# Query parts of the first group straight from SBUF to the score rows, and two scans behind the first maxima

### What is the reference?

```python
def _gla_scan(q, k, v, log_gate):        # 16 heads, 8 key and 16 value features each
    ...
    def step(state, inp):
        qq, kk, vv, gg = inp
        state = state * gg[..., None] + kk[..., :, None] * vv[..., None, :]
        out = jnp.einsum('bhd,bhde->bhe', qq, state)
        return (state, out)

def _L0_xattn_ref(decoder_input, encoder_output, W_q, W_k, W_v, W_o, b_o):
    ...
    Q = (decoder_input @ W_q).reshape(B, Sd, HEADS, HEAD_DIM)     # 16 heads of 16
    K = (encoder_output @ W_k).reshape(B, Se, HEADS, HEAD_DIM)
    V = (encoder_output @ W_v).reshape(B, Se, HEADS, HEAD_DIM)
    scores = jnp.einsum('bqhd,bkhd->bhqk', Q, K) / jnp.sqrt(jnp.float32(HEAD_DIM))
    attn = jax.nn.softmax(scores, axis=-1)
    out = jnp.einsum('bhqk,bkhd->bqhd', attn, V).reshape(B, Sd, E)
    return out @ W_o + b_o

x = _layernorm(x + _L0_attn_ref(x, ...))
x = _layernorm(x + _L0_xattn_ref(x, ctx_1024, ...))
x = _layernorm(x + _L0_ffn_ref(x, ...))
```

### Which lines change?

The columns of the key and query weights are ordered by group of four heads (group, feature, head) instead of half of eight heads (half, feature, head), and the HBM buffers have the group ahead of the feature. With that, one group of a part lies on 64 neighbouring partitions. For the first batch's first group the three query parts go by six transfers from SBUF to the rows of QS, one transfer for each of the six slots; the parts are still stored to HBM, behind them, for group 1. Ten instead of twelve scans stand ahead of the first maxima. At one place in the first stage nine products that nobody reads stand in place of four.

```diff
@@ -88,7 +88,7 @@
     *((f"m{h}.{i}", 0, 3 + i % 2) for h in range(4) for i in range(NT)), ("mr0", 0, 3), ("o1", 1, 0),
 ]
 
-EARLY_SCANS = 12
+EARLY_SCANS = 10
 
 
 def dealt(which, slot, tiles_in, heads):
@@ -118,7 +118,7 @@
 
 
 IN_WAITS = {
-    (0, 0, 3, "maxima"): 4, (0, 2, 3, "maxima"): 2, (0, 3, 0, "maxima"): 2, (0, 3, 1, "maxima"): 3, (0, 6, 1, "score"): 1,
+    (0, 0, 3, "maxima"): 9, (0, 2, 3, "maxima"): 2, (0, 3, 0, "maxima"): 2, (0, 3, 1, "maxima"): 3, (0, 6, 1, "score"): 1,
     (0, 6, 1, "maxima"): 4, (0, 13, 1, "score"): 3, (0, 14, 0, "maxima"): 4,
     (1, 1, 3, "score"): 4, (1, 6, 0, "others"): 3, (1, 6, 3, "maxima"): 3,
     (2, 1, 1, "maxima"): 2, (2, 1, 2, "maxima"): 2, (2, 1, 3, "score"): 2, (2, 5, 1, "maxima"): 5,
@@ -369,7 +369,8 @@
         K_hi = sem("K_hi", 2); K_r1 = sem("K_r1", 2); K_mid = sem("K_mid", 2); K_lo = sem("K_lo", 2); K_out = sem("K_out", 48)
         Q_hi = sem("Q_hi", 2); Q_r1 = sem("Q_r1", 2); Q_mid = sem("Q_mid", 2); Q_lo = sem("Q_lo", 2); Q_out = sem("Q_out", 96)
         K_in = [sem(f"K_in{g}") for g in range(NG)]
-        Q_in = [sem(f"Q_in{g}") for g in range(NG)]
+        Q_in = [sem(f"Q_in{g}", 48 * (g == 0)) for g in range(NG)]
+        Q_in0 = first_sem("Q_in0_direct")
         m_step = sem("m_step", 3); m_parts = sem("m_parts", 1); m_in = sem("m_in")
         pv_done = sem("pv_done"); d_sh = sem("d_sh"); d_ln = sem("d_ln"); d_inv = sem("d_inv"); normal = sem("normal"); dense = [sem(f"dense{g}") for g in range(NG)]
         x2_done = sem("x2_done"); mix_p = sem("mix_p"); mix_done = sem("mix_done")
@@ -472,18 +473,24 @@
 
             def keys_of(b, g, at, parts_in):
 
-                src = t["k_parts"][b, 0:parts_in, :, 4 * g:4 * g + 4, :].rearrange("p d h n -> d p (h n)")
+                src = t["k_parts"][b, 0:parts_in, g].rearrange("p d h n -> d p (h n)")
                 sp.dma_start(KS[HD * at:HD * (at + parts_in), 4 * g:4 * g + 4, :], src).then_inc(K_in[g], 16)
 
             def queries_of(b, g, at, part, times):
 
-                src = t["q_parts"][b, part, :, 4 * g:4 * g + 4, :].rearrange("d h n -> d (h n)")
+                src = t["q_parts"][b, part, g].rearrange("d h n -> d (h n)")
                 sp.dma_start(QS[HD * at:HD * (at + times), 4 * g:4 * g + 4, :],
                              src.unsqueeze(1).broadcast_to([HD, times, 4 * S])).then_inc(Q_in[g], 16)
 
+            def first_queries(at, part, times):
+
+                for copy in range(times):
+                    first, end = HD * at + copy, HD * (at + times)
+                    sp.dma_start(QS[first:end:times, 0:4, :], parts[0:4 * HD, part, 0, :]).then_inc(Q_in0, 16)
+
             def part_out(dram, b, p, m, done):
 
-                dst = t[dram][b, p].rearrange("d (m h) n -> m d h n", m=ND)[m]
+                dst = t[dram][b, p, 2 * m:2 * m + 2].rearrange("g d h n -> (g d h) n")
                 sp.dma_start(dst, parts[:, p, m, :]).then_inc(done, 16)
 
             def keys_in(b, g):
@@ -567,14 +574,15 @@
                 sp.wait_ge(*read("K1", 0))
                 part_out("k_parts", 0, 2, 1, K_out)
                 sp.wait_ge(Q_hi0, 1)
-                part_out("q_parts", 0, 0, 0, Q_out0[0])
+                first_queries(*SLOTS_Q[0])
                 sp.wait_ge(Q_mid0, 1)
-                part_out("q_parts", 0, 1, 0, Q_out0[1])
+                first_queries(*SLOTS_Q[1])
                 sp.wait_ge(*read("Q0", 0))
-                part_out("q_parts", 0, 2, 0, Q_out0[2])
+                first_queries(*SLOTS_Q[2])
+                for p in range(3):
+                    part_out("q_parts", 0, p, 0, Q_out0[p])
                 for p in range(3):
                     sp.wait_ge(Q_out0[p], 16)
-                    queries_of(0, 0, *SLOTS_Q[p])
                 for key_slots in SLOTS_K:
                     keys_of(0, 1, *key_slots)
                 for query_slots in SLOTS_Q:
@@ -858,9 +866,9 @@
                     ins.then_inc(filled(f"V{m}", 0), 1)
 
             def first_max(h, i):
-                if i == 0 and h % 4 == 0:
-                    pe.wait_ge(K_in[h // 4], count(48, 0, 48))
-                    pe.wait_ge(Q_in[h // 4], count(48, 0, 48))
+                if i == 0 and h == 0:
+                    pe.wait_ge(K_in[0], count(48, 0, 48))
+                    pe.wait_ge(Q_in0, 16 * 6)
                 n = f"m{h}.{i}"
                 pe.wait_ge(*free_for(n, 0))
                 pe.matmul(bank(n, 0)[:, :], QS[0:NS, h, i * P:(i + 1) * P], KS[0:NS, h, :],
@@ -1088,6 +1096,7 @@
             def second_batch(at):
 
                 if at == (2, 0):
+                    act.wait_ge(Q_in0, 16 * 6)
                     act.wait_ge(Q_out, 144 + FIRST)
                     for p in range(3):
                         act.wait_ge(Q_out0[p], 16)
@@ -2135,7 +2144,7 @@
 
     eh = np.arange(D).reshape(H, DV).T.reshape(-1)
     ve = (DV * np.arange(H)[None, :, None] + np.array([value_feature(k) for k in range(DV)]).reshape(2, 1, VQ)).reshape(-1)
-    de = np.arange(D).reshape(ND, H // ND, HD).transpose(0, 2, 1).reshape(-1)
+    de = np.arange(D).reshape(NG, H // NG, HD).transpose(0, 2, 1).reshape(-1)
     xwo = np.zeros((NG, 4, 32, D), np.float32)
     xwo[:, :, :HD] = i["L0_xattn_W_o"].reshape(NG, 4, HD, D)
     hsel = np.zeros((P, 2, 32), np.float32)
@@ -2171,7 +2180,7 @@
         arrays[f"in_{name}"] = np.ascontiguousarray(a)
         t[name] = nc.dram_tensor(f"in_{name}", a.shape, mybir.dt.from_np(a.dtype), kind="ExternalInput").ap()
     for name in ("k_parts", "q_parts"):
-        t[name] = nc.dram_tensor(name, (B, 3, HD, H, S), BF16, kind="Internal").ap()
+        t[name] = nc.dram_tensor(name, (B, 3, NG, HD, 4, S), BF16, kind="Internal").ap()
     t["v_rows"] = nc.dram_tensor("v_rows", (B, ND, P, S), F32, kind="Internal").ap()
     t["out"] = nc.dram_tensor("out_0", (B, S, D), F32, kind="ExternalOutput").ap()
     build(nc, t)
```

### What did one profiled run look like?

How to read it: one execution, slowest core, us unless ns; L and a number is a source line. 1 busy time by engine, 2 the same in 40 slices (tenths; PEclk the granted TensorE clock), 3 DMA queues, 4 the chain that set the end, 5 groups by cost and what they waited for, 6 DMA issues and landing times.

```text
span 485.4 us, 6371 instructions
## 1 busy us (share of the span) xinstructions
PE 444.4 (92%) x1975; PEld 188.4 (39%) x1975; DVE 377.6 (78%) x640; ACT 285.5 (59%) x512; POOL 227.9 (47%) x226
## 2 busy tenths in 40 slices
PE   8999999999998989999989999998999988899994
PEld 3433543234332224453343323443433432334563
DVE  2889989966688898487998898599858589854475
ACT  4244462453477677644877766546686644777543
POOL 5577897750169995421689874424022011020100
PEclk9999999999999999999999999999999999999999
DMA  6846646423497524025944204230243310000101
GB/s 203 279 131 168 172 137 174 93 62 77 118 234 191 134 53 121 15 64 162 235 127 124 71 1 120 76 78 2 65 110 76 79 54 2 2 0 2 45 1 43
DMA packets 26512, 47.33 MB, mean 97 GB/s; under 512 B 5456, under 2 KB 16368, under 8 KB 26480
## 3 DMA queue, kind: packets, MB, share of 16 engines
q1 hardware_dynamic: 24512, 44.05, 34.2%
q10 hardware_dynamic: 1968, 2.88, 2.3%
HBM read 35.19 MB, written 9.96 MB: 93 GB/s over the span
## 4 chain that ended last, share of the span: by engine, by line
PE 55%; DVE 24%; ACT 9%; issue 7%; DMA 2%; ACTq 1%; SPq 1%; POOL 1%; DVEq 0%
PE bank L670 15%; PE bank L684 11%; DVE MX L1707 10%; PE bank L745 7%; PE bank L731 6%; PE bank L722 6%; ACT PT L1276 4%; PE bank L835 3%; PE bank L702 2%; DVE W L1605 2%; DVE W L1850 2%; DMA k_parts<-parts 1%; DVE st L1578 1%; PE bank L963 1%; ACTq L1257 1%
## 5 line engine op out<-in xcount | busy, mean ns | idle before, releaser
L1707 DVE TENSOR_REDUCE MX<-bank 128x1 f32<-128x512 f32 x256 | 165.5, 681 | 63.9 <-PE bank L722 61.9
L1276 ACT ACTIVATE PT<-bank 128x512 f32<-128x512 f32 x256 | 144.5, 597 | 82.8 <-PE bank L731 78.1
L722 PE MATMUL bank<-KS,QS 96*128 96x512 bf16 x240 | 87.5, 382 | 16.4 <-DVE MX L1707 15.6
L731 PE MATMUL bank<-QS,KS 99*128 99x512 bf16 x256 | 94.1, 383 | 7.3 <-ACT PT L1276 5.4
L2035 POOL TENSOR_TENSOR W<-qT,W 128x512 f32<-128x512 f32 x48 | 63.3, 1323 | 18.2 <-DVE W L1850 7.2
L745 PE MATMUL bank<-PT,Vs 128*32 128x512 f32 x512 | 68.2, 604 | 2.8 <-ACT PT L1276 2.8
L731 PEld LDWEIGHTS bank<-QS,KS 99*128 99x128 bf16 x256 | 24.0, 97 | 94.9 <-issue 54.3
L722 PEld LDWEIGHTS bank<-KS,QS 96*128 96x128 bf16 x240 | 23.3, 97 | 63.8 <-DVE MX L1707 39.8
L2024 POOL TENSOR_TENSOR W<-kT,W 128x512 f32<-128x512 f32 x32 | 41.7, 1303 | 6.7 <-ACT kT L1123 6.7
L1605 DVE TENSOR_TENSOR_SCAN W<-bank,W 128x512 f32<-128x512 f32 x32 | 38.8, 1211 | 0.3 <-ACT bank L1138 0.3
L1850 DVE TENSOR_TENSOR_SCAN W<-bank,W 128x512 f32<-128x512 f32 x32 | 37.9, 1208 | 0.2 <-POOL W L2082 0.2
(11 more groups left out here) (232 smaller groups left out, 731.5 us busy)
## 6 DMA issues: line engine op xcount, KB each, us to landing
W<-v_rows SPq DMA_DIRECT2D x20, 512.0 KB, 9.5
k_parts<-parts SPq DMA_DIRECT2D x24, 128.0 KB, 2.3
KS<-k_parts SPq DMA_DIRECT2D x16, 192.0 KB, 3.5
q_parts<-parts SPq DMA_DIRECT2D x24, 128.0 KB, 2.4
QS<-q_parts SPq DMA_DIRECT2D x16, 192.0 KB, 3.5
cT<-in_cT SPq DMA_DIRECT2D x4, 512.0 KB, 4.3
xtok<-in_x SPq DMA_DIRECT2D x4, 512.0 KB, 10.7
W<-v_rows ACTq DMA_DIRECT2D x4, 512.0 KB, 6.3
```

The costliest lines, as they stand in the source:

```text
L722: pe.matmul(bank(n, b)[:, :], QS[0:NS, h, i * P:(i + 1) * P], KS[0:NS, h, :], start=True, stop=True).then_inc(filled(n, b), 1)
L731: pe.matmul(bank(name, b)[:, :], KS[0:NR, h, kt * P:(kt + 1) * P], QS[0:NR, h, :], start=True, stop=True).then_inc(filled(name, b), 1)
L1276: act.activation(PT[:, n % 2, j, :], bank(name, b)[:, :], ACT.Exp).then_inc(emptied(name, b), 1)
L1707: dve.tensor_reduce(MX[:, NT * h + i:NT * h + i + 1], bank(n, b)[:, :], AX.X, ALU.max).then_inc(emptied(n, b), 1)
```

### How long did it take before?

| | before |
|---|---|
| time, median of 3 runs | 487.34 us (487.2 to 488.62) |
| the profiled execution | 487.45 us, span 485.4 us |
| TensorE busy | 444.4 us (92%) |
| VectorE busy | 377.6 us (78%) |
| ScalarE busy | 285.5 us (59%) |
| GpSimd busy | 227.9 us (47%) |
| chain that ended last, by engine | TensorE 55%, VectorE 24%, ScalarE 9%, issue 7%, DMA 2% |

### What was expected?

TensorE was taken to bound most of the span, sharing the limit with VectorE where the change acts. The sum was 487.3 + 2.3 - 0.1 = 489.5 us; the forecast was 489.3 us, range 486.4 to 490.6 us.

### Did it help?

New time over old: 1.010, so slower.

The changed kernel takes 492.47 us (median of 6, 490.56 to 494.57) against 488.07 us before (median of 6, 487.2 to 489.11): ratio 1.010, 95% interval 1.0079 to 1.0121. It is slower by about 4.4 us.

A forecast was written before the change was run, and what follows sets the result against it.

The forecast's parts named there:

- the first score product would not move: Between query parts and first scores: the chain avoids the HBM trip, so the first score product stays at 74.92 us.
- the strongest way to the other side: Second half's key stores land earlier, TensorE reaches the first maximum 2 us or more sooner: 485.5 us; faster by over 0.3%: 0.16.
- the layout would be worth nothing: The layout leaves the pieces of the transfers as long as they were, so it was put at zero.
- the two scans stand on the path: Behind the first maxima, where VectorE has no gap: two scans moved there add 2 x 1.14 = 2.28 us.
- TensorE's next product moves with VectorE's maximum: Next heads' maxima move from 92.96 to about 96 us, and TensorE's product at 93.70 us, released by the first, with them.
- five more fillers only occupy TensorE within its wait: Five more fillers at 0.215 us each only occupy TensorE within VectorE's some 2.3 us wait for it.
- the 0.1 us taken off: The last term of the sum 487.3 + 2.3 - 0.1 = 489.5 us, given without a stated source.

### Why the prediction missed

The main cause of the loss is that GpSimd's products for the second batch, which depend on VectorE's scans one by one, went behind the maxima together with the two scans. In the kernel before, GpSimd had four products left there and ended at 94.17 us; with two scans moved it had six and one key product, and ended at 99.00 us in the kernel with the scans moved alone. That execution's first score product was 1.53 us late, for a slow clock at its start. TensorE's sums, which need all these products, started 0.06 us behind GpSimd's end in both: 3.30 us later than before, counted from the first score product. The size is that of the three instructions more: GpSimd's run took 9.60 us instead of 5.94 and began 0.36 us sooner. With the key product of 1.2 us taken out of that run and VectorE's scans left where they were, the sums came 1.21 us earlier. An execution of the changed kernel with four fillers in place of nine, at full clock around the change, was 3.2 us longer than before by its span. In the kernel before it was close to a tie: GpSimd ended 0.06 us ahead of those sums, and the chain reached them through VectorE's next maximum, whose score product started at 93.70 us.

Point by point:

- That the first score product would not move, since the chain to it ran through TensorE's value products and fillers and not through the queries' trip: right. In the execution of the changed kernel with four fillers, whose clock was at 1.00 from the start, it came at 74.60 us, against 74.75 before. VectorE's last query part was ready 1.08 us sooner there (70.51 against 71.59 us), but TensorE had other products until 71.5 us; so the earlier first score, which the prediction named as the strongest way to the other side, came to 0.15 us.
- That the layout would be worth nothing: right where it acts. With the direct transfers and the layout alone the last sums started 19.49 us behind the first score, 19.48 before. The stores did land sooner (median 2.3 to 1.7 us for keys, 2.4 to 1.9 us for queries). That kernel as a whole took 489.05 us against 487.37; its profiled execution lost this in the first 20 us, at a clock of 0.88 and 0.95, and for the other three the cause is open.
- That the two scans stand on the path with 2 x 1.14 = 2.28 us, and that TensorE's next product moves with VectorE's maximum: this is the step that failed. The sum followed VectorE alone to TensorE and left out the engine between them for the same scans. GpSimd set a longer delay, 3.30 us. The term itself was real and hidden behind the other: in the changed kernel VectorE's next maxima began 2.09 us later than before, counted from the first score product. With GpSimd's key product done early and its last two products cut to 16 of 512 columns, which leaves out part of the second batch's output, the sums started 1.70 us later than before; there VectorE's gate product took 1.23 us beside an idle GpSimd instead of 1.61.
- That five more fillers only occupy TensorE within its wait: right at full clock, wrong at half clock. With 13 more fillers ahead of the third quarter's sums the clock stayed at 1.00, the nine fillers took 2.11 us, and TensorE still waited 0.35 us for GpSimd; the time was 492.53 us all the same. In the profiled execution of the changed kernel TensorE idled 2.93 us ahead of the third quarter's sums, its granted clock was 0.50 from 93 to 99 us, the nine fillers took 2.80 us, and the last sums began 2.37 us behind GpSimd's end. By an estimate, five fillers at 0.215 us are 1.1 us of that, since the clock was up again for the last of them, and the slow products ahead are the rest.
- The sum came to 489.5 us and the forecast to 489.3; neither the 0.1 us taken off nor the 0.2 us between the two has a row. The range ended at 490.6 us. Without a fall of the clock the cost is 487.3 + 3.3 = 490.6 us, about the fastest execution (490.56 us at a mean clock of 0.997). The profiled one, 494.57 us at 0.985, adds 2.3 us for the half clock and the fillers behind the idle, and 1.5 us for a slow start. That the other executions split in the same way fits their times and clocks, but is only argued: they have no trace.

The prediction named the clock nowhere, though the change moved a product that TensorE waits for. On the clock the Trainium skill, in "TensorE: Matmul & The Clock Gate", Part 1, says that the throttled state is the default and that activity releases it. The trace of the profiled execution agrees (0.50 behind 2.93 us of idle). Another execution, of the kernel with four fillers, had the same idle of 2.93 us and stayed at 1.00, so the price of such an idle was not the same each time. The two differ in their start as well: the first had its clock at 0.86 in the first 10 us, the second at 1.00. What decides between them is not shown.

### What carries over to other kernels?

When work of one engine is moved past a point, list every engine that consumes it item by item, and move those items along in the sum: here each scan fed a product on GpSimd, which is slower per item (1.23 us against 1.14) and had one more instruction queued between. Three more instructions behind the maxima were three times 1.22 us. An engine that shows 47% busy over the span can still be the last to finish in one stretch; its longer idle time ahead (9.88 us, 6.69 before) is the sign that its work was pushed to the far side of a wait. A filler is free only while the wait it fills lasts at the clock it was counted at.

### What did the runs show of the hardware?

One GpSimd product took nearly twice its usual time. The products of this line in the kernel after, from 91 us on (ns, minimum, median, maximum):

```profile
L2044 POOL TENSOR_TENSOR W<-xr,W x5: 1262/1272/2251, 91.8 to 97.7; 128x512 f32<-128x512 f32 x5
```

The long one, 2251 ns, began at about 95.5 us and ran beside VectorE's product of the gate (two inputs in SBUF, 95.01 to 96.62 us). That product took 1.608 us here and 1.230 us where GpSimd stood idle beside it. Beside the scans, which read one input from PSUM, GpSimd kept 1.26 us. The Trainium skill, "GPSIMD Engine Reference", section "Key points", says that GpSimd shares its SBUF interfaces with VectorE, in contention with VectorE instructions that have two SBUF inputs. The traces agree, by the 2251 ns beside two inputs in SBUF and the 1.26 us beside one in PSUM. The long product costs about 1 us of GpSimd's run behind the maxima, before (2261 ns) and after alike.

The six direct transfers of 64 KB from SBUF to SBUF landed in 2.1 us (median), where the way through HBM took 2.4 us to store (128 KB) and 3.1 to 3.5 us to load (64 to 192 KB), in medians over all batches of the kernel before. The first score product did not wait for either.
